# Base addresses loaded 4 to 18 at a time, and layer 1's index batches ordered at the first chunk of a batch, in a two-layer graph kernel

### What does this kernel compute?

```python
# layer 0
score = K[src] * Q[dst] / sqrt(dh) * (edge_attr @ WE)
score = exp(clip(score.sum(-1), -5.0, 5.0))
wV = segment_sum(V[src] * score, dst); Z = segment_sum(score, dst)
x = layernorm(x + batchnorm(x + wV / (Z + 1e-6)))
# layer 1
e = leaky_relu(a_src[src] + a_dst[dst], 0.2)
e = exp(e - segment_max(e, dst)[dst])
alpha = e / (segment_sum(e, dst)[dst] + 1e-16)
out = segment_sum(alpha * xl[src], dst) + bias
```

### What does the change do?

Registers are held for several bases, and one load fills them all: 16 on SyncE and 8 on VectorE in layer 0; 8 on SyncE, 18 on ScalarE and 10 on VectorE in layer 1 (4, 8, 2 or fewer at the start and in the last turn). The load stands at the first chunk of an unrolled turn, in place of one load for each use. In layer 1 SyncE orders the index batch in the step of chunk 0 of each 8, where it was that of chunk 4; it waits for the same gather as before. The diff, cut to its core:

```diff
+def base_registers(eng, ctx, n, name):
+
+    return [ctx.enter_context(eng.register(name=f"{name}{i}")) for i in range(n)]
+
+
+def load_bases(eng, m, regs, c):
+
+    eng.load(regs, m["base_row"][0:1, bass.ds(c, len(regs))])
+
+
+def known_base(nc, eng, reg):
+
+    return nc.s_assert_within(eng.snap(reg), 0, N - 1, skip_runtime_bounds_check_because="a chunk's base is one of its destinations")
...
@@ layer 0, SyncE
-            def load_window(c, u):
-                base = sp.value_load(m["base_row"][0:1, bass.ds(c, 1)], min_val=0, max_val=N - 1)
+            bases = base_registers(sp, regs, V, "sp0_base")
+
+            def load_window(u, j):
+                base = known_base(nc, sp, bases[j])
                 sp.dma_start(qw[:, u % 4], m["q_table"][bass.ds(base, W), :]).then_inc(window_in[u % 4], 16)
...
+            load_bases(sp, m, bases[0:4], 0)
             for u in range(4):
                 load_window(u, u)
 
             def body(c, v, peeled):
+                if v == 0:
+                    load_bases(sp, m, bases[0:V - 4] if peeled else bases, c + 4)
                 sp.wait_ge(spread, c + 1 + LEAD)
                 if not (peeled and c + 4 >= NC):
                     load_edges(c + 4, v)
-                    load_window(c + 4, v)
+                    load_window(v, v)
...
@@ layer 0, VectorE
+            bases = base_registers(dve, regs, U, "dve0_base")
+
             def add_up(c, u):
                 b = u % 2
-                base = dve.value_load(m["base_row"][0:1, bass.ds(c, 1)], min_val=0, max_val=N - 1)
-                window = acc[:, 0:2, bass.ds(base, W)]
+                window = acc[:, 0:2, bass.ds(known_base(nc, dve, bases[u]), W)]
...
             def body(c, u, peeled):
+                if u == 0:
+                    load_bases(dve, m, bases, c)
...
@@ layer 1, SyncE
-            def load_window(c, u):
-                base = sp.value_load(m["base_row"][0:1, bass.ds(c, 1)], min_val=0, max_val=N - 1)
-                sp.dma_start(adw[:, u % U], m["ad_row"][bass.ds(base, W)].partition_broadcast(P)).then_inc(ad_in[u % U], 16)
+            bases = base_registers(sp, regs, U, "sp1_base")
+
+            def load_window(u):
+                base = known_base(nc, sp, bases[u])
+                sp.dma_start(adw[:, u], m["ad_row"][bass.ds(base, W)].partition_broadcast(P)).then_inc(ad_in[u], 16)
 
             load_src(0, 0)
             load_src(B * K, 1)
+            load_bases(sp, m, bases, 0)
             for u in range(U):
-                load_window(u, u)
+                load_window(u)
 
             def body(c, u, peeled):
+                if u % U == 0 and not (peeled and c + U >= NC):
+                    load_bases(sp, m, bases, c + U)
                 sp.wait_ge(largest, c + 1)
                 if not (peeled and c + U >= NC):
-                    load_window(c + U, u)
-                if u % B == 4 and not (peeled and c + 12 >= NC):
-                    sp.wait_ge(xl_in[u + 3], landed(c, u, 16 * K, V) + past[u + 3])
+                    load_window(u % U)
+                if u % B == 0 and not (peeled and c + 2 * B >= NC):
+                    sp.wait_ge(xl_in[u + B - 1], landed(c, u, 16 * K, V) + past[u + B - 1])
                     load_src((c - u) * K + (u // B + 2) * (B * K), u // B)
...
@@ layer 1, ScalarE
-            def weigh(c, u, first=False):
+            bases = base_registers(act, regs, V + 2, "act1_base")
+
+            def weigh(c, u, j, first=False):
                 b = u % 2
-                base = act.value_load(m["base_row"][0:1, bass.ds(c, 1)], min_val=0, max_val=N - 1)
+                base = known_base(nc, act, bases[j])
                 act.wait_ge(shifted, c + 1)
...
-            weigh(0, 0, True)
-            weigh(1, 1, True)
+            load_bases(act, m, bases[0:2], 0)
+            weigh(0, 0, 0, True)
+            weigh(1, 1, 1, True)
             logits(4, 4)
 
             def body(c, u, peeled):
+                if u == 0:
+                    load_bases(act, m, bases[0:V] if peeled else bases, c)
                 if not (peeled and c + 2 >= NC):
-                    weigh(c + 2, (u + 2) % V)
+                    weigh(c + 2, (u + 2) % V, u + 2)
...
@@ layer 1, VectorE
-            def new_max(c, u, first=False):
+            bases = base_registers(dve, regs, U + 2, "dve1_base")
+
+            def new_max(c, u, j, first=False):
                 b = u % 2
-                base = dve.value_load(m["base_row"][0:1, bass.ds(c, 1)], min_val=0, max_val=N - 1)
-                running = third[:, bass.ds(base, W)]
...
-            def rescale(c, u):
-                base = dve.value_load(m["base_row"][0:1, bass.ds(c, 1)], min_val=0, max_val=N - 1)
-                window = acc[:, 0:2, bass.ds(base, W)]
+            def rescale(c, u, j):
+                window = acc[:, 0:2, bass.ds(known_base(nc, dve, bases[j]), W)]
...
+                if u == 0:
+                    load_bases(dve, m, bases[0:U] if peeled else bases, c)
                 if not done(3):
                     max_column(c + 3, (u + 3) % U)
                 if not done(4):
                     find_off(c + 4, (u + 4) % U)
                 if not done(2):
-                    running = new_max(c + 2, (u + 2) % U)
+                    running = new_max(c + 2, (u + 2) % U, u + 2)
                 if not done(4):
                     mask(c + 4, (u + 4) % U)
                 if not done(2):
                     shift(c + 2, (u + 2) % U, running)
-                window = rescale(c, u)
+                window = rescale(c, u, u)
                 if not done(4):
                     find_top(c + 4, (u + 4) % U)
                 add_up(c, u, window)
```

More of the change, by code:

```diff
@@ L268, in edges0 @@
         ps_iota = ps("ps_iota", [P, CE])[:, 0:W]
+        regs = ctx.enter_context(ExitStack())
         block = ctx.enter_context(nc.Block())
@@ L1140, in max_column @@
                 nc.vector.tensor_reduce(col[:, b:b + 1], ps_top[0:W, b, 0:P], AX, ALU.max).then_inc(column, 1)
-            def new_max(c, u, first=False):
+            bases = base_registers(dve, regs, U + 2, "dve1_base")
+            def new_max(c, u, j, first=False):
                 b = u % 2
-                base = dve.value_load(m["base_row"][0:1, bass.ds(c, 1)], min_val=0, max_val=N - 1)
-                running = third[:, bass.ds(base, W)]
+                running = third[:, bass.ds(known_base(nc, dve, bases[j]), W)]
                 if not first:
@@ L1176, in add_up @@
                                         ALU.add).then_inc(added, 1)
+            load_bases(dve, m, bases[0:2], 0)
             for c in range(2):
@@ L1182, in _ @@
                 max_column(c, c)
-                shift(c, c, new_max(c, c, c == 0))
+                shift(c, c, new_max(c, c, c, c == 0))
             for c in range(2, 4):
```

### What did one profiled run look like?

How to read it: one execution, slowest core, us unless ns; L and a number is a source line. 1 busy time by engine, 2 the same in 40 slices (tenths; PEclk the granted TensorE clock), 3 DMA queues, 4 the chain that set the end, 5 groups by cost and what they waited for, 6 DMA issues and landing times. The chain is left out here.

```text
span 4872.9 us, 89502 instructions
## 1 busy us (share of the span) xinstructions
PE 3697.1 (76%) x21539; PEld 3216.5 (66%) x21540; DVE 3150.7 (65%) x8358; ACT 1413.8 (29%) x4197; POOL 3331.2 (68%) x3412
## 2 busy tenths in 40 slices
PE   6999999999999999994366666666666666666662
PEld 5988888888898888883235555555555555555531
DVE  1776666666666667664756666666666666666665
ACT  3222222222222222220343333333333333333334
POOL 3677777777777777773327777777777777777702
PEclk9999999889989989996685555555555555555575
DMA  7555555555555555556223233233332323332213
GB/s 274 154 164 158 161 162 160 158 157 161 160 158 158 161 160 162 160 163 149 55 85 61 60 60 61 60 60 60 60 60 60 61 60 61 60 60 60 60 64 103
DMA packets 345713, 544.87 MB, mean 112 GB/s; under 512 B 145099, under 2 KB 197453, under 8 KB 344278
## 3 DMA queue, kind: packets, MB, share of 16 engines
q0 software_dynamic: 132880, 330.18, 26.2%
q1 hardware_dynamic: 211399, 203.94, 14.9%
q10 hardware_dynamic: 1392, 10.30, 0.9%
HBM read 503.60 MB, written 40.50 MB: 112 GB/s over the span
## 5 line engine op out<-in xcount | busy, mean ns | idle before, releaser
L345 POOL DMA_INDIRECT kv_g<-kv_table,idx x1661 | 1628.7, 981 | 573.7 <-issue 491.6
L1028 POOL DMA_INDIRECT xg<-xl_table,idx x1661 | 1595.7, 961 | 526.4 <-issue 505.2
L1057 PE MATMUL ps_sum<-pw,xg 128*128 128x64 f32 x3328 | 819.1, 428 | 88.5 <-DVE pws L1161 88.5
L1057 PEld LDWEIGHTS ps_sum<-pw,xg 128*128 128x128 f32 x3328 | 740.9, 328 | 210.3 <-DVE pws L1161 210.3
L460 ACT ACTIVATE pex<-score 128x512 f32<-128x512 f32 x416 | 261.6, 629 | 1623.6 <-DVE score L523 1615.6
L1046 PE MATMUL ps_tops<-ident,top 128*64 128x128 f32 x416 | 163.4, 393 | 623.9 <-DVE top L1134 623.9
L409 PE MATMUL ps_sum<-hot,kv_g 128*128 128x64 f32 x3328 | 483.6, 291 | 129.0 <-DVE kv_g L529 128.5
L1095 ACT ACTIVATE raw<-adw,xg 128x64 f32<-128x64 f32 x1664 | 442.5, 336 | 476.8 <-DMA xg<-xl_table,idx 475.7
L1120 DVE SCALAR_TENSOR_TENSOR ps_lg<-raw 128x256 f32<-128x256 f32 x416 | 187.6, 451 | 598.4 <-ACT raw L1095 598.4
L409 PEld LDWEIGHTS ps_sum<-hot,kv_g 128*128 128x128 f32 x3328 | 424.5, 200 | 192.6 <-DVE kv_g L529 160.2
L1046 PEld LDWEIGHTS ps_tops<-ident,top 128*64 128x64 f32 x416 | 53.5, 129 | 690.4 <-issue 690.3
(11 more groups left out here) (138 smaller groups left out, 5126.8 us busy)
## 6 DMA issues: line engine op xcount, KB each, us to landing
eat<-in_edges SPq DMA_DIRECT2D x416, 256.0 KB
kv_g<-kv_table,idx POOLq DMA_INDIRECT x1661
xg<-xl_table,idx POOLq DMA_INDIRECT x1661, 2.6
qw<-q_table SPq DMA_DIRECT2D x416, 32.0 KB
adw<-ad_row SPq DMA_DIRECT2D x416, 32.0 KB, 2.9
kv_table<-kv_out SPq DMA_DIRECT2D x25, 512.0 KB, 2.6
xl_table<-xl SPq DMA_DIRECT2D x25, 264.0 KB
q_table<-q_out SPq DMA_DIRECT2D x25, 256.0 KB, 3.0
```

Of the source, the lines that this page charges most:

```text
L345: nc.gpsimd.indirect_dma_start(out=kv[:, u, k], out_offset=None, in_=m["kv_table"], in_offset=bass.IndirectOffsetOnAxis(ap=idx[:, i, u * K ...
L1028: nc.gpsimd.indirect_dma_start(out=xg[:, u, k], out_offset=None, in_=m["xl_table"], in_offset=bass.IndirectOffsetOnAxis(ap=idx[:, u // B, ...
L1057: nc.tensor.matmul(ps_sum[:, b, 0:W], xg[:, u, k, 0:D], pw[:, b, k], start=(k == 0), stop=(k == K - 1))
```

### What were the times without the change?

| what | value |
|---|---|
| time, median of 3 runs (lowest to highest) | 4879.98 us (4879.02 to 4881.54) |
| profiled execution: its own time | 4874.7 us |
| profiled execution: span in the trace | 4872.9 us |
| mean granted TensorE clock | 0.712 |
| PE, DVE, ACT, POOL busy | 76%, 65%, 29%, 68% of the span |
| layer 0: first and last gather start | 78.8 and 2232.2 us |
| layer 1: first and last gather start | 2536.4 and 4637.3 us |

### What was expected?

GpSimd's gathers were taken to bound both loops, 2202 and 2122 us of a 4873 us span, unchanged. Only the drains gain: 4880.0 - 3.8 (2.5 and 1.3) = 4876.2 us; predicted 4876 us, 8 in 10 between 4866 and 4884.

### What happened to the run time?

The changed kernel took 4855.06 us (median of 8 runs, 4850.81 to 4861.49), the kernel before 4879.5 us (median of 8, 4872.14 to 4886.45). The profiled execution of the changed kernel spans 4854.0 us, 18.9 us less than the one before.

What follows compares the result with a forecast made beforehand.

Steps and rivals of the forecast that it cites:

- GpSimd's gathers pace both loops: Both edge loops: 1661 gathers each, at 981 and 961 ns, with gaps of about 0.30 us, take 2202 and 2122 us.
- the change leaves GpSimd's instructions alone: Both loops: register loads leave only the queues of SyncE, ScalarE and VectorE, so GpSimd's own instructions stay the same.
- nothing of it reaches the end: Steady part of layer 0: VectorE's saved idle time becomes longer waiting for gathered rows, so the kernel's end gains nothing.
- the 271.1 us of unexplained idle time: VectorE ahead of layer 0's 416 additions, 0.65 us each: most of this idle time should go.
- VectorE would wait longer for gathered rows: Steady part of layer 0: VectorE waits for gathered rows longer by the idle time that it saves.
- the index batch ordered at chunk 0 costs nothing: Layer 1's SyncE: same eighth-gather wait; windows ordered about 10 us ahead, enough for a landing of 2.9 us.
- the two drains behind the last gathers: After each layer's last gather: 2.5 us gained in layer 1 over some five chunks, 1.3 us in layer 0 from two additions.
- the worst case: Layer 1: late windows cost GpSimd half a microsecond for each of 52 index batches, 26 us, giving 4906 us; slower overall 0.07.

Runs made afterwards that it cites:

- later pair of traces: Kernel before and whole changed kernel, both unaltered, profiled again in one batch on another chip; ratios 1.0007 and 0.9954 to that batch's kernel before (4882.7 us).

### Why was the prediction wrong?

The main cause of the 24 us: layer 0's VectorE no longer loads a base before each addition, and its multiply of gathered values by weights, whose two operands both lie in SBUF, holds up GpSimd's gathers for less. Gathers that began inside this multiply took 58.1 us more than the median gather, added up over layer 0, before the change, and 47.6 us after it. In the seven traces of kernels that keep this multiply as it is, this held time is 58.1 to 66.9 us where VectorE loads one base for each chunk of layer 0 (four traces) and 43.2 to 47.6 us where it loads eight at a time (three traces). With only this part of the change undone the kernel took 4880.1 us, against 4882.7 for the kernel before and 4861.6 for the whole change in the same batch of runs: 18.4 of the 21.0 us hang on it. With the multiply's second operand moved to PSUM no gather was held, layer 0's gathers added up to 1570.6 us in the kernel before and 1570.7 us in the changed one, and only 4.4 us of the change's gain were left.

Why the held time falls is shown only in part. VectorE's multiply starts 0.22 us sooner after the clip of the scores, a fixed earlier step of the same chunk (median 0.877 us in place of 1.096), and the gathers that it held for long found 0.384 us of it left on average in place of 0.455. But the sooner start is not enough by itself. An estimate from the trace before, with each multiply moved 0.22 us ahead and the gathers left where they are, gives 60.9 us of held time, against 57.5 us for the trace as it is by the same rule (a gather is held for what is left of the multiply at its start, less 0.13 us, unless it starts within 0.04 us of the multiply's own start). The two engines fell into another rhythm. In the changed kernel 133 of the 416 multiplies began 0.875 to 1.0 us after the start of a gather, in the kernel before 30. What sets that rhythm stays open.

Point by point:

- That GpSimd's gathers pace both loops, and that the gaps between them would not move: right. The idle time ahead of them went from 573.7 to 573.8 us in layer 0 and from 526.4 to 526.0 us in layer 1.
- That "the change leaves GpSimd's instructions alone" and that, of VectorE's saved time in the steady part, "nothing of it reaches the end": this is the step that failed. It took the mean of 981 ns for the length of a gather. The median was 946 ns and the maximum 1466 ns; 177 long gathers carried 58 us above the median, and 176 of them began inside VectorE's multiply. A saving on an engine off the path moved the time at which it collides with the engine on the path. The number of long gathers hardly moved (177 and 185), their mean excess fell from 0.327 to 0.256 us: 58 us became 47 us in the first two traces, one of each kernel. In a later pair of traces the sum of layer 0's gathers fell by 15.5 us (1636.7 to 1621.1), and with VectorE's part in layer 0 undone it was 21.2 us above that again.
- That most of the 271.1 us of unexplained idle time ahead of layer 0's additions should go: right. 6.6 us of it were left.
- That VectorE would wait longer for gathered rows: right. The wait of layer 0's first product for them rose from 193.4 to 300.1 us in the first two traces and from 213.7 to 240.2 us in the later pair.
- That the index batch ordered at chunk 0 costs nothing, though the windows are then ordered closer to their use: nothing of such a cost can be seen. The median time of layer 1's windows from order to landing rose from 2.9 to 4.6 us, and the kernel with every part of the change but layer 0's VectorE part took 0.9996 of the time before.
- That the two drains behind the last gathers bring 3.8 us, 2.5 in layer 1 and 1.3 in layer 0: half right. From layer 1's last gather to the end the five traces whose layer 1 VectorE loads ten bases at a time have 233.6 to 235.0 us and the four others 235.6 to 236.6 us, so a microsecond or two is there. From layer 0's last gather to layer 1's first the first pair of traces fell from 304.2 to 302.2 us, but the later pair rose from 303.2 to 306.4 us: a gain of 1.3 us cannot be told from the spread.
- That in the worst case SyncE would stand at the eighth gather and GpSimd lose half a microsecond for each index batch: it did not come. GpSimd waited for layer 1's indices once, 20.1 us, against 20.3 us before.

The Trainium skill, page "SBUF — State Buffer", section "SBUF: two separate sides", says that VectorE and GpSimd share a pair of SBUF ports as an exclusive lock, and that a VectorE operation with two SBUF inputs contends with a GpSimd operation that reads SBUF. The trace of layer 0 agrees: 176 of its 177 long gathers began inside such a multiply, and with one operand in PSUM none of the 269 that began inside it was held. The same section says that whichever starts first gets the pair for the whole instruction and that the other is fully blocked. Where the multiply is first, the trace agrees to within the last 0.13 us. Where the gather is first, it differs. 34 multiplies of the kernel before took over 700 ns, up to 756 in place of the median 684; each of them began between 0.035 us before and 0.02 us after the start of a gather, and none of these gathers took more than 948 ns. The 238 multiplies that began later in a gather, by 0.04 us or more, took 693 ns at most. So a gather can hold the multiply too, but only at its own start and for 0.07 us at most, and not for its 0.95 us. One such meeting, multiply and gather of the kernel before, and the two multiplies as minimum, median and maximum, with both operands in SBUF and with one in PSUM:

```profile
635.92 0.75 DVE L529 TENSOR_TENSOR kv_g<-kv_g,pex 128x512 f32<-128x512 f32 x1
635.94 0.95 POOL L345 DMA_INDIRECT kv_g<-kv_table,idx  x1 [0.30 <-issue]
...
L529 DVE TENSOR_TENSOR kv_g<-kv_g,pex x416: 683/684/756, 132.7 to 2241.9; 128x512 f32<-128x512 f32 x139
...
L531 DVE TENSOR_TENSOR kv_g<-kv_g,ps_iota x416: 678/680/689, 134.2 to 2184.6; 128x512 f32<-128x512 f32 x139
```

Left open: layer 0's VectorE part alone gave 12 us in one batch of runs, and taking it out of the change cost 18 us in another, on another chip. Whether the rest of the change helps this part or the batches differ by that much was not tried. That layer 1's gathers were 5.1 us shorter after the change in the first two traces is no shown effect of it. Those held by two of layer 1's own VectorE operations on SBUF operands account for it (28.2 us above the median before, 23.3 us after), but in the other seven traces they come to 17.7 to 19.8 us, with the change and without.

### What carries over to other kernels?

Before a paced engine's operation is priced by its mean, look at its minimum, median and maximum: a tail above a sharp median means that something holds it, and what runs beside the long ones in the timeline is the first suspect. Here VectorE operations that read two operands from SBUF cost GpSimd time although VectorE had slack; the largest gain was not in the change at all but in the place of one operand (62 us, in a run that left the weights out, against 24). Most of this change's gain came from when such an operation runs and not from the time that it saved, and such a gain could not be forecast from the time saved. So a change of this kind is judged by timing with the collision in place and with it taken away.

### What did the runs show of the hardware?

- A gather that starts while VectorE works on two SBUF operands takes longer by the rest of that operation less 0.13 us (0.455 us left, 0.327 us more; 0.384 us left, 0.256 us more), and by nothing where less than that is left. Where both start within some 0.03 us of each other the gather is not held, and the multiply takes up to 0.07 us more. With the second operand in PSUM the same multiply, 0.68 us long, costs the gather nothing and is never longer than 689 ns.
- Layer 1 has the same on a smaller scale: of the gathers of the kernel before that began inside the leaky ReLU, which reads one SBUF tile as both operands, 109 were long and took 0.21 us more each; 111 began inside the 0.22 us subtraction of two SBUF tiles and took 0.04 us more each.
- One load that fills many registers is not as cheap as one of a single register: on VectorE 0.31 us for one, 0.60 us for 8 and 1.07 us for 10; on SyncE 0.27, 0.52 for 8 and 0.98 for 16; on ScalarE 0.28 and 1.46 us for 18 (medians). VectorE of layer 0 thus spends 0.60 us for 8 chunks in place of 8 times 0.31 us.
